# Stage two of a four-stage fp32 network on one core: the experts' product taken in pairs, with the routing mask as a rounded fp32 product over 128 rows

## What was changed

The mask product goes from bf16 with 8 rows (`negsel` and `hotTb`) to rounded fp32 (F32R) with 128 rows; rows 8 to 127 are zero in both operands, and the second copy of the one-hot tile by ScalarE goes away. Two experts take the two halves of one PSUM bank, and the GELUs of a pair wait for both of its `up` products. There are four GELU buffers instead of two, and TensorE issues `up`, `up`, `down`, `down`. The product with the bias `b_e2` has 128 rows instead of 8.

```diff
-        hotT = [sb(f"hotT{l}", [NE, NT]) for l in LANES]
+        hotT = [sb(f"hotT{l}", [P, NT], F32R) for l in LANES]
-        he = [sb(f"he{c}", [P, NT]) for c in range(2)]
-        hotTb = [sb(f"hotTb{l}", [NE, NT], BF16) for l in LANES]
-        b_e2 = sb("b_e2", [NE, D])
+        he += [sb(f"he{c}", [P, NT]) for c in (2, 3)]
+        negsel = sb("negsel", [P, NE, P], F32R)
+        b_e2 = sb("b_e2", [P, D])
...
+            for l in LANES:
+                pool.memset(hotT[l][:, :].bitcast(F32), 0.0).then_inc(fill_done, 1)
...
             def gelu(n, l, e):
-                act.wait_ge(he_ps, n * NE + (e + 1))
-
-                if e >= 2:
-                    act.wait_ge(e_done, n * NE + (e - 1))
-                act.activation(he[e % 2][:, :], ps[:, HE + e % 2, 0:NT], ACT.Gelu,
+                act.wait_ge(he_ps, n * NE + (e // 2 * 2 + 2))
+
+                if e >= 4:
+                    act.wait_ge(e_done, n * NE + (e - 3))
+                act.activation(he[e % 4][:, :], ps[:, HE + e // 2 % 2, NT * (e % 2):NT * (e % 2) + NT], ACT.Gelu,
                                bias=vec("b1", e)).then_inc(he_ready, 1)
...
                 if have(0):
                     gelu(n, l, 4)
+                    gelu(n, l, 5)
                 if have(2):
                     act.wait_ge(S["b_ht_ps"], n + 3)
...
-                if have(0):
-                    gelu(n, l, 5)
                 if have(1):
                     act.wait_ge(S["b_hott_ps"], n + 2)
-                    act.activation(hotT[o][:, :], ps[0:NE, LATE, 0:NT], ACT.Copy)
-                    act.activation(hotTb[o][:, :], ps[0:NE, LATE, 0:NT], ACT.Copy).then_inc(S["b_hotT"], 1)
+                    act.activation(hotT[o][0:NE, :], ps[0:NE, LATE, 0:NT], ACT.Copy).then_inc(S["b_hotT"], 1)
...
             def up(n, q, e):
-                if e >= 2:
-                    pe.wait_ge(he_ready, n * NE + (e - 1))
-                bk = ps[:, HE + e % 2, 0:NT]
-                pe.matmul(bk, negsel[:, e, :], hotTb[q % 2][:, :], start=True, stop=True, skip_group_check=True)
+                if e >= 4 and e % 2 == 0:
+                    pe.wait_ge(he_ready, n * NE + (e - 2))
+                bk = ps[:, HE + e // 2 % 2, NT * (e % 2):NT * (e % 2) + NT]
+                pe.matmul(bk, negsel[:, e, :], hotT[q % 2][:, :], start=True, stop=True, skip_group_check=True)
...
-                        pe.matmul(ps[:, ACC, P * c:P * c + P], hotT[l][:, P * c:P * c + P], b_e2[:, :],
+                        pe.matmul(ps[:, ACC, P * c:P * c + P], hotT[l][:, P * c:P * c + P].bitcast(F32), b_e2[:, :],
                                   start=(c == 0), stop=True, skip_group_check=True)
                     up(n, q, 2)
+                    up(n, q, 3)
                     down(n, 0)
                     down(n, 1)
-                    up(n, q, 3)
...
-                    down(n, 2)
                     up(n, q, 4)
-                    down(n, 3)
+                    up(n, q, 5)
...
-                    up(n, q, 5)
-                    down(n, 4)
+                    down(n, 2)
+                    down(n, 3)
...
                     up(n, q, 6)
+                    up(n, q, 7)
+                    down(n, 4)
                     down(n, 5)
-                    up(n, q, 7)
```

More of the change, by code:

```diff
@@ L222, in build @@
         rows = sb("rows", [P, 7, D])
-        negsel = sb("negsel", [NE, NE, P], BF16)
+        he = [sb(f"he{c}", [P, NT]) for c in range(2)]
         t_h = [sb(f"t_h{k}", [P, 2, D]) for k in range(4)]
         t_yo, t_on, t_z, t_o = (tok("t_" + n) for n in ("yo", "on", "z", "o"))
-        hotT = [sb(f"hotT{l}", [NE, NT]) for l in LANES]
+        hotT = [sb(f"hotT{l}", [P, NT], F32R) for l in LANES]
         x = sb("x", [P, 2 * NB, D])
@@ L237, in build @@
         stage_f = [sb("stage_rep", [P, P]), sb("stage_band", [P, NBLK * SPAN]), sb("stage_same", [P, NBLK * BLK]),
-                   sb("stage_negsel", [NE, NE, P])]
+                   sb("stage_negsel", [P, NE, P])]
         t_xn, t_y, t_zn, t_ctx = (tok("t_" + n) for n in ("xn", "y", "zn", "ctx"))
@@ L475, in _ @@
             pool.memset(eps2[:, :], EPS * EPS).then_inc(fill_done, 1)
-            pool.wait_ge(fill_done, 6)
+            for l in LANES:
+                pool.memset(hotT[l][:, :].bitcast(F32), 0.0).then_inc(fill_done, 1)
+            pool.wait_ge(fill_done, 8)
             pool.wait_ge(w_loaded["a"], W_ALL["a"])
@@ L1796, in down @@
                 for c in range(2):
-                    last = pe.matmul(ps[:, ACC, P * c:P * c + P], he[e % 2][:, P * c:P * c + P],
+                    last = pe.matmul(ps[:, ACC, P * c:P * c + P], he[e % 4][:, P * c:P * c + P],
                                      w_e2[:, e, :], start=False, stop=True, skip_group_check=True)
@@ L2300, in lay_out @@
     r["w_e2"] = v["L0_ffn_w2"].transpose(2, 0, 1)
-    r["b_e2"] = v["L0_ffn_b2"]
+    r["b_e2"] = np.concatenate([v["L0_ffn_b2"], np.zeros((P - NE, D), f)], 0)
     r["rows"] = np.broadcast_to(np.stack([v[n] for n in (
@@ L2336, in lay_out @@
     e = np.arange(NE)
-    r["c_negsel"] = np.where(e[:, None, None] == e[None, :, None], 0.0, NEG).astype(f) * np.ones((1, 1, P), f)
+    r["c_negsel"] = np.zeros((P, NE, P), f)
+    r["c_negsel"][0:NE] = np.where(e[:, None, None] == e[None, :, None], 0.0, NEG)
     r["c_iota"] = np.broadcast_to(e.astype(f), (P, NE))
```

## The program it belongs to

```python
h = layernorm(x + attn_out, ln1_g, ln1_b)
flat = h.reshape(-1, C)                                  # C = 128
logits = flat @ router_w.T + router_b                    # E = 8
_, top_i = jax.lax.top_k(softmax(logits), 2)
assign = jnp.max(top_i, axis=-1)
out = jnp.zeros_like(flat)
for e in range(E):
    he = gelu(flat @ w1[e].T + b1[e])
    oe = he @ w2[e].T + b2[e]
    out = jnp.where((assign == e)[:, None], oe, out)
return layernorm(h + out, ln2_g, ln2_b)
```

## Where the time went without the edit

| what | value |
| --- | --- |
| time, median of 3 (lowest to highest) | 943.93 us (940.36 to 977.26) |
| the profiled execution: its time, its span | 941.17 us, 939.3 us |
| mean granted clock of TensorE | 0.900 |
| busy over the span: PE, PEld | 87%, 71% |
| busy over the span: DVE, ACT, POOL | 70%, 63%, 47% |
| share of the chain that ended last: PE, DVE, ACT, POOL | 62%, 19%, 7%, 6% |
| first and last mask product (L1790) | 192.8 us, 468.3 us |

### Its profile

How to read it: one execution, slowest core, us unless ns; L and a number is a source line. 1 busy time by engine, 2 the same in 40 slices (tenths; PEclk the granted TensorE clock), 3 DMA queues, 4 the chain that set the end, 5 groups by cost and what they waited for, 6 DMA issues and landing times.

```text
span 939.3 us, 21600 instructions
## 1 busy us (share of the span) xinstructions
PE 821.8 (87%) x8256; PEld 671.0 (71%) x8256; DVE 656.2 (70%) x1974; ACT 594.9 (63%) x1134; POOL 440.1 (47%) x774
## 2 busy tenths in 40 slices
PE   4889845789999999988967679999999999989996
PEld 4778735778888888766745457787877777767885
DVE  3687754867788788754289977777677868865622
ACT  4777842457667666646488648686794958554641
POOL 1576762324545545335468853535354354424101
PEclk9997875769899898978879779999999999999998
DMA  8300002100000000000000000000000000000000
GB/s 278 109 20 19 26 24 61 32 1 3 2 1 3 1 2 2 2 1 1 1 1 1 2 0 1 1 1 12 1 7 7 1 12 1 13 1 12 12 1 23
DMA packets 22150, 16.40 MB, mean 17 GB/s; under 512 B 2832, under 2 KB 20504, under 8 KB 21792
## 3 DMA queue, kind: packets, MB, share of 16 engines
q1 hardware_dynamic: 21040, 14.40, 5.0%
q10 hardware_dynamic: 1008, 0.63, 0.2%
HBM read 10.82 MB, written 4.19 MB: 16 GB/s over the span
## 4 chain that ended last, share of the span: by engine, by line
PE 62%; DVE 19%; ACT 7%; POOL 6%; issue 4%; DMA 1%; ACTq 0%; POOLq 0%; SPq 0%; DVEq 0%
PE ps L1717 12%; PE ps L1719 8%; PE ps L1718 8%; PE ps L1797 7%; PE ps L1730 6%; PE ps L2162 3%; PE ps L1790 3%; DVE wall L1376 3%; PE ps L1736 2%; PE ps L1712 2%; PE ps L2021 1%; ACT tau L705 1%; PE ps L2075 1%; ACT hbd L687 1%; PE ps L1821 1%
## 5 line engine op out<-in xcount | busy, mean ns | idle before, releaser
L1717 PE MATMUL ps<-h_h,wh_h 128*128 128x512 f32 x256 | 106.0, 414 | 1.4 <-DVE raw L1515 1.2
L1719 PE MATMUL ps<-h_l,wh_h 128*128 128x512 f32 x256 | 100.8, 394 | 0.0
L1718 PE MATMUL ps<-h_h,wh_l 128*128 128x512 f32 x256 | 100.7, 393 | 0.0
L1797 PE MATMUL ps<-w_e,he 128*128 128x128 f32 x512 | 86.8, 309 | 3.9 <-ACT he L737 3.6
L737 ACT ACTIVATE he<-ps,pp 128x256 f32<-128x256 f32 x128 | 59.7, 471 | 44.7 <-PE ps L1719 40.3
L1797 PEld LDWEIGHTS ps<-w_e,he 128*128 128x128 f32 x512 | 76.6, 221 | 6.2 <-ACT he L737 5.6
L583 POOL TENSOR_TENSOR term<-term 128x224 f32<-128x224 f32 (+2 forms) x48 | 37.9, 789 | 79.0 <-DVE term L1407 76.5
L1730 PEld LDWEIGHTS ps<-mov,hbd 32*128 32x128 f32 x2048 | 73.4, 220 | 0.0
L1730 PE MATMUL ps<-mov,hbd 32*128 32x32 f32 (+1 forms) x2048 | 72.2, 296 | 0.0
L1376 DVE TENSOR_TENSOR wall<-dec,wall 128x224 f32<-128x224 f32 (+6 forms) x112 | 48.7, 435 | 14.7 <-ACT dec L877 11.3
L1717 PEld LDWEIGHTS ps<-h_h,wh_h 128*128 128x128 f32 x256 | 48.7, 190 | 14.1 <-issue 2.7
(11 more groups left out here) (300 smaller groups left out, 2498.0 us busy)
## 6 DMA issues: line engine op xcount, KB each, us to landing
x<-in_x SPq DMA_DIRECT2D x16, 128.0 KB
w_h<-in_w_h SPq DMA_DIRECT2D x2, 1024.0 KB, 6.7
x<-x SPq DMA_DIRECT2D x16, 128.0 KB, 1.8
xB<-x SPq DMA_DIRECT2D x32, 64.0 KB
out_x<-xB SPq DMA_DIRECT2D x32, 64.0 KB
w_m<-in_w_m SPq DMA_DIRECT2D x3, 256.0 KB, 3.5
xB<-in_w_e SPq DMA_DIRECT2D x1, 512.0 KB
w_e<-in_w_e SPq DMA_DIRECT2D x1, 512.0 KB
```

The costliest lines, as they stand in the source:

```text
L1717: pe.matmul(dst, a_h, b_h, start=start, stop=True, skip_group_check=True)
L1718: pe.matmul(dst, a_l, b_h, start=False, stop=True, skip_group_check=True)
L1719: return pe.matmul(dst, a_h, b_l, start=False, stop=True, skip_group_check=True)
L1797: last = pe.matmul(ps[:, ACC, P * c:P * c + P], he[e % 2][:, P * c:P * c + P], w_e2[:, e, :], start=False, stop=True, skip_group_check=True)
```

## Forecast, written ahead of the run

The prediction took TensorE to bound stage two until VectorE becomes the limit. A gain of 31 us around the mask, perhaps 1 or 2 us more, less 6 us of waits on VectorE, made net 26 us: 917 us, range 903 to 932 us.

## On the chip

The kernel now needs 2.9% less time.

The changed kernel takes 914.07 us (median of 4 runs, 910.51 to 919.25) against 945.57 us for the kernel before (940.36 to 977.26). The ratio, from fast runs alone, is 0.9708, with a 95% interval of 0.9663 to 0.9753, or 27.6 us of 945.57 (0.0292 x 945.57); the two medians differ by 31.5 us as they stand, and by 29.9 us without the slow run of 977.26 us. The forecast was 917 us. The profiled execution has a span of 913.2 us against 939.3 us.

The account below looks back on a forecast made before the run.

Parts of the forecast that it names:

- The main cause: Stage two, around the mask product: giving the mask the same type and rows as its neighbours saves 31 us over 64 pairs.
- the excess: Mask product at 0.21 us and next product at 0.32 us, against 0.12 us: read as switching between 8 and 128 rows.
- The price in TensorE's queue: Stage two, up products: a pair of experts costs 1.06 us in place of 1.54 us, 0.48 us less for 64 pairs.
- Zero rows add no time: Products widened to 128 rows: the extra zero rows add no columns and hence no time.
- The bottleneck: Stage two: TensorE bounds the time until VectorE, needing 14.3 us of a 17.3 us step, becomes the limit.
- 6 us for waits on VectorE: Stage two: VectorE's chains of norms and softmax make TensorE wait at times, giving back 6 us of the gain.
- the bias product and the lighter waits: Stage two: the bias product and GELU waits by pairs with four buffers may add 1 or 2 us of gain.
- The strongest route to a slower kernel: Stage two: full-height products lower the granted clock from 0.88 to about 0.76; the kernel takes about 950 us.
- the 17.3 us: Length of a stage two step before the change, about 17.3 us, from which the forecast step was derived.
- a step of 15.3 us: Stage two: a step of about 17.3 us would become 15.3 us, before the time given back to waits on VectorE.
- the net 26 us: Whole kernel: net gain of 26 us, after 6 us given back from the saving in stage two.

## Afterwards

### Why the prediction was right, and which steps of it were off

**The main cause, as forecast.** The kernel went from 945.57 to 914.07 us (ratio 0.9708), in the main because of the number of rows of the mask product. An 8-row product between 128-row products cost 0.21 us, and the first product after it 0.32 us; with 128 rows each costs 0.12 us, although 120 of the rows are zeros. A full step of stage two went from 17.11 us on average to 15.40 us, some 1.1 us by less work, net of new waits, and 0.6 us by the granted clock, which is taken up below. Changed alone, the mask part (with the bias product over 128 rows) brought the kernel to 910.65 us from 941.93 us (ratio 0.9651); the pairs, banks, order and buffers alone to 939.43 us (0.997). Rows and type were separated: with the full change but a bf16 mask of 128 rows the kernel took 917.97 us (0.9719), and with a rounded fp32 mask of 8 rows 952.81 us (1.0089), where the mask product and its successor took 0.31 us each.

The prediction called the excess a switch between 8 rows and 128 rows, in and out, because weights can't be loaded behind a running product. A row of the kernel before bears the switch out: behind the bias product, which has 8 rows as well, the same mask product takes 0.11 us and not 0.21 us, while the 128-row product behind it still takes its 0.32 us:

```profile
270.31 0.51 PE ps L1900 x4
270.83 0.11 PE ps L1790
270.94 0.32 PE ps L1717
```

How the engine spends the time at the switch is argued. The Trainium skill, page "TensorEngine Tiling (Array Packing)", section "Key Properties", says that changing the tiling mode drains TensorE. The 0.29 us that a narrow product and its successor take beyond two full-height ones (0.21 + 0.32 - 0.24) would fit that, but no run here shows the drain, or that a product of 8 rows makes such a change of mode.

**The price in TensorE's queue came out, by two misses that cancel.** The forecast was 0.48 us a pair, 1.92 us a step of four pairs. At the same full clock, TensorE's busy time in a step went from 16.04 to 14.18 us, 1.86 us less. But the pair fell from 1.54 to 0.95 us, and not to 1.06: its first product, the mask, takes 0.12 us like the others, where the forecast kept 0.22 us. On the other side products beside the pairs became dearer, which the forecast put at nothing. In one step at the full clock, the kernel before against the one with the mask part alone, the four pieces of the bias product go from 0.51 to 0.64 us in the chain of a step, those of the router from 0.35 to 0.44 us, the turn of the one-hot tile from 0.22 to 0.35 us and two other turns from 0.48 to 0.57 us, 0.44 us together, while its eight `up` cost 2.2 us less. Zero rows add no time in the mask product, as said; in the bias product they came with 0.13 us more.

**The bottleneck moved to where it was said to, and sooner.** The prediction took 6 us for waits on VectorE in all, about 0.4 us a step. At full clock the step lost 1.11 us (16.51 to 15.40) of TensorE's 1.86 us, so 0.75 us a step came back: 9 x 0.75 = 6.8 us in nine full steps alone, of sixteen in all. This term was too small. TensorE's idle time in a step rose from 0.47 to 1.22 us, of which 0.9 us are one wait for a normed tile (its norm starts on VectorE) and 0.3 us one for the one-hot tile, which VectorE makes. With the mask product left out altogether, TensorE's busy time fell by another 0.81 us a step and the step by only 0.24 us (the kernel then took 910.21 us, ratio 0.9689 beside 0.9708). With one VectorE operation written for a quarter of its blocks, 0.69 us less of VectorE a step, the step fell by 0.31 us (906.99 us, ratio 0.9654).

**A step that was missed: what the pairs cost.** The prediction gave the bias product and the lighter waits 1 or 2 us of gain. Pairs, banks, order and buffers alone gave 0.3% (interval 0.01% to 0.6%), 2.5 us of 941.93; on top of the new mask they gave nothing, and the bias product became dearer. In the trace the step is 15.40 us with the pairs and 15.05 us with the mask part alone. Without the pairs, TensorE's one wait in a step is 0.8 us for a GELU, and none of VectorE for the messages is listed; with them the first is gone, and VectorE waits 0.3 us a step for the messages, TensorE 1.2 us for tiles that hang on VectorE's work. The pair order puts both `down` of a pair, 0.90 us in place of 0.44 us, between the turned one-hot tile and the messages, and this piece is on the chain of the changed kernel; that it makes the difference is argued, as no run changed the order alone. The whole-kernel ratios (0.9708 and 0.9651) have intervals that overlap, so this loss of some 0.35 us a step is shown in single traces and not by the timed runs.

**Another step that was missed: the clock went the other way.** The strongest route to a slower kernel was that full-height products would lower the granted clock from 0.88 to 0.76. It rose: in eleven steps in a row it was 0.93 before and 1.00 after. Seven of nine full steps before held one stretch at 0.5, which made them 17.29 us and not 16.51 us. The prediction took all of the 17.3 us as work. With the stretches gone, a 17.29 us step became 15.40 us, 1.89 us less: 1.11 us by less work and 0.78 us by the clock. The forecast was a step of 15.3 us before any waits on VectorE, or 15.7 us with its 0.4 us for them. The measured 15.40 us lies between by two errors against each other: the waits gave back 0.75 us and not 0.4 us, and the clock, which was left out, gave 0.78 us in such a step. Whether the change of the mask brought the clock gain stays open: in eleven like steps the clock was 1.00 in every kernel with a mask of 128 rows, but 0.98 with the 8-row mask in rounded fp32, and 0.97 with no mask product at all.

**And one outside the change.** Stage two became 33.0 us shorter from the first to the last mask product, more than the net 26 us of the forecast, but the part after it became 8.9 us longer. That the whole came out so near to the forecast is therefore in part luck. Nothing of the change acts in that part. The excess lies at the start of stage three. These are windows of the kernel before, and then of the kernel after, each from the end of the experts on (the later part stands first):

```profile
570.00:939.30 369.30, 347.68 (x1871) 277.09 (x1869) 248.95 (x640) 240.41 (x401) 141.10 (x250) 0.99 0.02 7
470.00:570.00 100.00, 69.41 (x391) 49.48 (x390) 87.30 (x195) 71.07 (x140) 71.51 (x123) 0.81 0.00 1
```

```profile
545.00:913.20 368.20, 346.21 (x1857) 275.54 (x1855) 247.42 (x638) 237.31 (x396) 141.46 (x250) 0.98 0.02 7
435.00:545.00 110.00, 78.85 (x409) 56.24 (x408) 90.04 (x203) 74.69 (x145) 72.92 (x126) 0.75 0.00 1
```

That stretch takes 110 us in place of 100 us at a clock of 0.75 in place of 0.81, with nearly the same number of instructions; what follows is equal within 1.1 us. In the profiles of the other kernels the time after the last mask product was 474.0 us (mask part alone), 472.0 us (pairs alone), 479.8 us (bf16 mask of 128 rows) and 474.1 us (rounded fp32 mask of 8 rows). It varies by several us, and whether the change has a part in it stays open.

### What to carry to other kernels

A matmul of few rows between matmuls of 128 rows was not cheap here for being small: price such a one by the chain of waits, together with the product after it, and try to fill it up with zero rows before trying another type. When an engine with 99% busy time is relieved, add up the next engine's busy time per step, and then look at which pieces of the relieved engine's work stand inside the next engine's loop, because these are what still counts there. Compare steps at the same granted clock before crediting a change with time; a busy share of 100% can hide a slow stretch, as it did in steps of 17.29 us here.

### What the runs showed of the hardware

**The switch costs more in rounded fp32 than in bf16.** At 8 rows the mask product took 0.21 us in bf16 and 0.31 us in rounded fp32, with 0.31 to 0.32 us for the product after it in both; at 128 rows both types took 0.12 us. The weight loads, by tile, of the kernel before, and then of the three kernels with another mask (8 rows in rounded fp32, 128 rows in bf16, 128 rows in rounded fp32; ns are least, median, largest):

```profile
L1790 PEld LDWEIGHTS ps<-hotTb,negsel x128: 89/91/145, 192.8 to 468.3; 8*128 8x128 bf16 x128
```

```profile
L1789 PEld LDWEIGHTS ps<-hotT,negsel x128: 181/181/283, 196.3 to 476.6; 8*128 8x128 f32 x128
```

```profile
L1793 PEld LDWEIGHTS ps<-hotTb,negsel x128: 95/96/152, 197.0 to 439.3; 128*128 128x128 bf16 x128
```

```profile
L1789 PEld LDWEIGHTS ps<-hotT,negsel x128: 187/190/338, 190.8 to 433.3; 128*128 128x128 f32 x128
```

The load depends on the type (91 and 181 ns at 8 rows) and hardly on the rows (91 and 96 ns in bf16, 181 and 190 ns in rounded fp32). The difference of 90 ns is near the 0.10 us by which the narrow product differs between the types, as if the load were exposed there; that is an inference. The Trainium skill, page "TensorE: Matmul & The Clock Gate", section "LDWEIGHTS (loading the stationary operand)", says that columns and not rows set the time of a load; the medians above, all for 128 columns, agree with that to within 6%.

**The clock fell in the middle of unbroken work.** In the kernel before, TensorE was recorded as busy all the time before and during the slow stretch. Windows within one step of it:

```profile
233.21:235.81 2.60, 2.60 (x76) 2.48 (x75) 2.24 (x10) 2.38 (x3) 2.11 (x4) 1.00 0.03 6
236.67:240.13 3.46, 3.46 (x17) 3.01 (x16) 2.62 (x6) 1.93 (x3) 1.82 (x4) 0.51 0.00 0
240.99:248.77 7.78, 7.78 (x117) 6.71 (x118) 6.57 (x31) 4.59 (x12) 2.18 (x5) 1.00 0.01 2
```

Ahead of the fall it did the 64 products of 32 by 32 for the scores (1.7 us), the bias product and the `up` of one expert. In the kernel with the 8-row mask in rounded fp32 and the same scores, eight of nine full steps ran at 1.00, and in the one without a mask product three of eleven steps ran at 0.89. So neither the narrow mask nor TensorE's load decides it alone, and what does was not settled.
